# Layer normalisation beside a selective scan, softplus's sum on TensorE, and a sixth drive product on GpSimd

## The edit

- `normalise` handles the first image only. The other seven are normalised inside the scan, a slice of 512 tokens in each of the first 56 passes, in another form: with tokens on the partitions, the gate multiplied into the centring matrix, the variance from ScalarE's accumulated squares, and turned back by a product with the identity.
- The two parts of softplus are added by TensorE (two products with the identity into PSUM), and ScalarE copies the sum out; GpSimd's addition is gone.
- GpSimd makes the drive of six units in a pass, not five.
- The steps at which the groups stand are new, and `u_rep` is loaded three units ahead, not four.

```diff
-POOL_UNITS = (2, 6, 11, 15, 19)
+POOL_UNITS = (2, 6, 10, 14, 18, 22)
...
+def over_first(eng, *stages):
+    most = max(lead for lead, _ in stages)
+    for s in range(-most, NS):
+        for lead, what in stages:
+            if 0 <= s + lead < NS:
+                what(0, s + lead)
...
-                over_slices(dve, (5, add), (1, scale), (0, shift))
+                over_first(dve, (5, add), (1, scale), (0, shift))
...
-        NPREP = 7
+        NPREP = 10
-        LOW_AT = 2
-        DT_AT = (4, 6, 8)
-        CONV_AT = ((14, 14, 14), (16, 16, 16), (18, 18, 18))
-        SUM_AT = (7, 9)
-        U_AT = (8, 10)
+        LOW_AT = 1
+        DT_AT = (3, 4, 5)
+        CONV_AT = ((13, 14, 14), (15, 16, 16), (17, 18, 18))
+        SUM_AT = (7, 8, 9)
+        U_AT = (10, 12)
-        B_AT = (11, 7)
+        B_AT = (11, 13)
-        U_STORE_AT = (11, 13)
+        U_STORE_AT = (12, 14)
-        SLICE_AT, Z_AT = 15, (20, 22)
-        SUM_Y_AT, PROJECT_AT, RES_AT, OUT_STORE_AT = (0, 10), 12, 13, 14
+        SLICE_AT, Z_AT = 15, (21, 22)
+        SUM_Y_AT, PROJECT_AT, RES_AT, OUT_STORE_AT = (0, 10), 11, 12, 13
+        NORM_IN_AT, NORM_GATE_AT, CENTRE_AT, TOKENS_AT, SQUARE_AT, SCALE_AT = 5, 10, 12, 13, 14, 15
+        TURN_AT, NORM_OUT_AT, NORM_STORE_AT = 20, 21, 22
...
-                    if n % 8 == 4:
-                        load_u(*later(4, u, n, it, dr))
+                    if n % 8 == 5:
+                        load_u(*later(3, u, n, it, dr))
...  TensorE, in prep
+                    if m in SUM_AT:
+                        g = SUM_AT.index(m)
+                        pe.wait_ge(prep_out, NPREP * pn + 7 + g)
+                        pe.wait_ge(soft_step, 2 * (2 * pn + g // 2) + 2)
+                        nc.tensor.matmul(prep_ps[:, :], w["ident"][:, :], soft[:, PART[g]], start=True, stop=False)
+                        nc.tensor.matmul(prep_ps[:, :], w["ident"][:, :], dt_sb[:, PART[g]], start=False, stop=True).then_inc(prep_done, 1)
...  TensorE
+                def norm(m, p, it, dr, slicing):
+                    if m == CENTRE_AT:
+                        pe.wait_ge(norm_in, 48 * (p + 1))
+                        pe.wait_ge(centrer_gated, p + 1)
+                        if slicing:
+                            pe.wait_ge(res_ready, p - OUT_LAG + 1)
+                        else:
+                            pe.wait_ge(prep_out, NPREP * (p + 2))
+                        for j in range(NBLK):
+                            to, tok = prep_ps[:, j * C:(j + 1) * C], slice(j * P, (j + 1) * P)
+                            nc.tensor.matmul(to, nh[:, tok], gated_centrer[:, :], start=True, stop=False)
+                            mm = nc.tensor.matmul(to, nx[:, tok], w["centrer"][:, :], start=False, stop=True)
+                        mm.then_inc(centred, 1)
+                    if m == TURN_AT:
+                        pe.wait_ge(tokens_scaled, p + 1)
+                        pe.wait_ge(prep_out, NPREP * (p + 2) + 3)
+                        for j in range(NBLK):
+                            mm = nc.tensor.matmul(prep_ps[0:C, j * P:(j + 1) * P], ntok[:, j, :], w["ident"][:, :], start=True, stop=True)
+                        mm.then_inc(turned_back, 1)
...  ScalarE, in prep
+                    if m - 1 in SUM_AT:
+                        g = SUM_AT.index(m - 1)
+                        act.wait_ge(prep_done, NPREP * pn + 8 + g)
+                        nc.scalar.copy(dt_sb[:, PART[g]], prep_ps[:, :]).then_inc(prep_out, 1)
...  ScalarE, norm (waits left out here)
+                        nc.scalar.activation(gated_centrer[:, :], w["centrer"][:, :], ACT.Copy, scale=gate_now[:, 0:1]).then_inc(centrer_gated, 1)
+                        nc.scalar.copy(ntok[:, :, :], prep_ps[:, 0:NBLK * C].rearrange("p (j c) -> p j c", j=NBLK)).then_inc(tokens_out, 1)
+                            mm = nc.scalar.activation(squares[:, j, :], ntok[:, j, :], ACT.Square, accum_out=nstat[:, 0, j:j + 1])
+                        nc.scalar.activation(nstat[:, 1, :], nstat[:, 0, :], ACT.Ln, bias=neps[:, 0:1], scale=1.0 / C).then_inc(norm_step, 1)
+                        nc.scalar.activation(nstat[:, 2, :], nstat[:, 1, :], ACT.Exp, scale=-0.5).then_inc(norm_step, 1)
+                            mm = nc.scalar.activation(ntok[:, j, :], ntok[:, j, :], ACT.Copy, scale=nstat[:, 2, j:j + 1])
+                        nc.scalar.activation(nout[:, :], prep_ps[0:C, :], ACT.Identity, bias=w["lng"][:, 1:2], scale=w["lng"][:, 0:1]).then_inc(norm_out, 1)
...  GpSimd, in prep
-                        if m == SUM_AT[h]:
-                            pool.wait_ge(soft_step, 2 * (2 * pn + h) + 2)
-                            nc.gpsimd.tensor_tensor(dt_sb[:, HALVES[h]], soft[:, HALVES[h]], dt_sb[:, HALVES[h]], ALU.add).then_inc(dt_ready, 1)
```

More of the change, by code:

```diff
@@ L602, in _, with normalise @@
                 nc.scalar.mul(w["a"][:, :], w["a"][:, :], -1.0)
-def normalise(nc, d, gate):
+def normalise(nc, d, gate, w):
     RING = 8
@@ L617, in normalise @@
         one = sb("one", [C, C])
-        centrer = sb("centrer", [C, C])
-        lng = sb("lng", [C, 2])
+        centrer, lng = w["centrer"], w["lng"]
         eps = sb("ln_eps", [C, 1])
@@ L662, in load @@
                     sp.dma_start(x_in[:, r, :], d["x_tok"][b, :, s * SL:(s + 1) * SL]).then_inc(loaded[r], 16)
-                over_slices(sp, (0, load))
+                over_first(sp, (0, load))
                 sp.wait_ge(ln_set, 1)
@@ L669, in _ @@
                 for r in range(RING):
-                    sp.wait_ge(stored[r], 16 * (B * NS // RING))
+                    sp.wait_ge(stored[r], 16 * (NS // RING))
             @block.vector
@@ L743, in store, with scan @@
                     act.dma_start(xn[b, :, HALO + s * SL:HALO + (s + 1) * SL], xo[:, s % RING, :]).then_inc(stored[s % RING], 16)
-                over_slices(act, (4, square), (2, invert), (0, store))
-def scan(nc, d, w):
+                over_first(act, (4, square), (2, invert), (0, store))
+def scan(nc, d, w, gate_all):
     with ExitStack() as ctx:
@@ L768, in scan @@
         NDA, NSLOT, NHR, NHC = 4, 3, 4, 6
+        NBLK = SL // P
         dt_rep = pair("dt_rep", lambda n: sb(n, [P, 2, T]))
@@ L799, in scan @@
         res = sb("res", [C, SL])
+        nh = sb("nh", [C, SL])
+        nx = sb("nx", [C, SL])
+        gated_centrer = sb("gated_centrer", [C, C])
+        gate_now = sb("gate_now", [C, 1])
+        nstat = sb("nstat", [P, 3, NBLK])
+        neps = sb("neps", [P, 1])
+        ntok = sb("ntok", [P, NBLK, C])
+        squares = sb("squares", [P, NBLK, C])
+        nout = sb("nout", [C, SL])
         u_ps = [ctx.enter_context(nc.psum_tensor(f"u_ps{i}", [P, 2 * SL], F32)) for i in range(NSLOT)]
@@ L845, in scan @@
         out_stored = sem("out_stored")
+        norm_in = sem("norm_in")
+        centrer_gated = sem("centrer_gated")
+        centred = sem("centred_first")
+        tokens_out = sem("tokens_out")
+        norm_step = sem("norm_step")
+        tokens_scaled = sem("tokens_scaled")
+        turned_back = sem("turned_back_first")
+        norm_out = sem("norm_out")
+        norm_stored = sem("norm_stored_first")
         CARRY_AT = 10
         SKIP_AT = 3
-        NPREP = 7
+        NPREP = 10
         PART = (slice(0, SL), slice(SL, T), slice(T, T + SL))
@@ L925, in slice_of, with norm_slice @@
             return it // CHUNKS - 1, (it + 1) % CHUNKS * T
+        def norm_slice(it, dr):
+            return it // CHUNKS + 1, it * 3 % CHUNKS * T + dr * SL
         def run(eng, *tasks):
@@ L932, in ahead @@
                         if has == kind:
-                            what(m, pn, 0, pn, False)
+                            what(m, pn, 0, pn, (False, False))
             ahead("conv", 0)
@@ L941, in run, with iteration @@
             ahead("conv", 1)
-            def iteration(it, gates, slices):
+            def iteration(it, gates, slices, norms):
                 for dr in range(2):
@@ L954, in iteration @@
                             elif kind == "prep":
-                                what(m, p + 1, it + dr, 1 - dr, slices[dr])
+                                what(m, p + 1, it + dr, 1 - dr, (slices[dr], norms))
                             elif kind == "conv":
-                                what(m, p + 2, it + 1, dr, slices[dr])
+                                what(m, p + 2, it + 1, dr, (slices[dr], norms))
                             elif kind == "gate" and gates[dr]:
-                                what(m, p + 1 - OUT_LAG, it + dr, 1 - dr)
+                                what(m, p + 1 - OUT_LAG, it + dr, 1 - dr, norms)
+                            elif kind == "norm" and norms:
+                                what(m, p, it, dr, slices[dr])
                             elif kind == "slice" and slices[dr]:
-                                what(m, p - OUT_LAG, it, dr)
+                                what(m, p - OUT_LAG, it, dr, norms)
                     for kind, what in tasks:
@@ L967, in run @@
```

(108 more changed lines are left out.)

16 lines of the change are left out of this document (8 added, 8 removed).

## The computation

```python
x  = residual + gamma * h * a                    # h: convolved activations, a: gate
mu, var = xh.mean(-1), xh.var(-1)                # over the 96 channels of a token
xn = (xh - mu) * rsqrt(var + 1e-05) * ln_g + ln_b
def mamba(x_seq):
    x, z = split(x_seq @ W_in)                   # 192 channels each
    x = silu(causal_conv(x, conv_w, conv_b))     # four taps
    proj = x @ W_xproj
    dt = softplus(proj[..., :6] @ W_dt + b_dt)
    Bm, Cm = proj[..., 6:22], proj[..., 22:]
    h = exp(dt * A) * h + dt * Bm * x            # 16 states a channel, step by step
    y = einsum('bds,bs->bd', h, Cm) + x * D
    return y * silu(z) @ W_out
out = mamba(x_seq) + flip(mamba(flip(x_seq)))
```

## Where the time went without the edit

| | before |
|---|---|
| median time | 5626.34 us |
| profiled execution, its time | 5622.07 us |
| its span | 5620.2 us |
| VectorE busy | 5265.8 us (94%) |
| GpSimd busy | 4899.0 us (87%) |
| TensorE busy | 4417.3 us (79%), weight loads 1176.0 us |
| ScalarE busy | 3184.7 us (57%) |
| granted TensorE clock, mean | 0.753 |

### Its profile

One profiled execution on the slowest core, in us unless ns is written; L12 is line 12 of the kernel. 1 busy time (PEld: TensorE's weight loads), 2 busy tenths in 40 slices (PEclk: granted clock), 3 DMA queues, 4 the chain that ended last, 5 costly groups with the idle time before them and its releaser, 6 DMA issues. The chain is left out here.

```text
span 5620.2 us, 74988 instructions
## 1 busy us (share of the span) xinstructions
PE 4417.3 (79%) x17412; PEld 1176.0 (21%) x17412; DVE 5265.8 (94%) x3821; ACT 3184.7 (57%) x5221; POOL 4899.0 (87%) x2361
## 2 busy tenths in 40 slices
PE   6878577778878787788887887878778887788887
PEld 4553111111111111111111111111111111111111
DVE  5556499999999999999999999999999999999997
ACT  2237455555555566555666555665555566655564
POOL 0020299999999999999999999999999999999998
PEclk9999776667777777777777777777777777777777
DMA  2238555556656556666656665666665665666666
GB/s 75 76 92 241 164 189 184 186 183 200 212 191 202 196 196 197 207 193 209 191 194 196 204 204 198 196 196 197 202 208 189 206 194 194 198 206 198 205 193 200
DMA packets 365955, 1062.74 MB, mean 189 GB/s; under 512 B 71396, under 2 KB 119926, under 8 KB 315340
## 3 DMA queue, kind: packets, MB, share of 16 engines
q1 hardware_dynamic: 355724, 1045.89, 57.8%
q10 hardware_dynamic: 8064, 14.16, 0.8%
q0 software_dynamic: 1984, 1.06, 0.1%
HBM read 849.20 MB, written 211.63 MB: 189 GB/s over the span
## 5 line engine op out<-in xcount | busy, mean ns | idle before, releaser
L1464 POOL TENSOR_TENSOR hc<-hring,c_rep 128x1024 f32<-128x1024 f32 x1541 | 3599.4, 2358 | 73.1 <-DVE hring L1419 69.6
L1419 DVE TENSOR_TENSOR_SCAN hring<-decay,carry,u_ps 128x1024 f32<-128x1024 f32 x1221 | 2833.8, 2346 | 0.0
L1170 PE MATMUL u_ps<-stack_b,w_spread 48*128 48x512 bf16 x2442 | 992.4, 495 | 1008.6 <-DVE hring L1419 1003.7
L1401 DVE TENSOR_TENSOR u_ps<-u_ps,u_rep 128x1024 f32<-128x1024 f32 x1221 | 1491.7, 1222 | 69.0 <-DMA u_rep<-u_scr 52.9
L1295 ACT ACTIVATE decay<-dt_rep,w_a 128x1024 f32<-128x1024 f32 x1222 | 1396.4, 1145 | 221.2 <-DVE hring L1419 208.1
L1188 PE MATMUL y_ps<-hc,w_gather 128*32 128x512 f32 x6144 | 1131.2, 818 | 0.0
L1295 ACT ACTIVATE u_ps<-dt_rep,w_a 128x1024 f32<-128x1024 f32 x322 | 359.3, 1116 | 1104.2 <-DVE hring L1419 1103.9
L1451 POOL TENSOR_TENSOR drive_p<-u_rep,b_rep 128x1024 f32<-128x1024 f32 x322 | 759.5, 2359 | 10.7 <-DMA u_rep<-u_scr 10.7
L1419 DVE TENSOR_TENSOR_SCAN hring<-u_ps,carry,drive_p 128x1024 f32<-128x1024 f32 x321 | 755.7, 2354 | 0.0
L1170 PEld LDWEIGHTS u_ps<-stack_b,w_spread 48*128 48x128 bf16 x2442 | 144.8, 100 | 2371.0 <-DVE hring L1419 2166.7
L1211 PE MATMUL prep_ps<-xn,w_conv 128*128 128x512 f32 x792 | 476.6, 749 | 27.2 <-DMA xn<-xn_scr 25.5
(11 more groups left out here) (148 smaller groups left out, 4044.3 us busy)
## 6 DMA issues: line engine op xcount, KB each, us to landing
dt_rep<-dt_scr SPq DMA_DIRECT2D x194, 1024.0 KB, 5.9
u_rep<-u_scr SPq DMA_DIRECT2D x194, 1024.0 KB, 8.0
c_rep<-bc_scr SPq DMA_DIRECT2D x260, 512.0 KB, 4.9
b_rep<-bc_scr SPq DMA_DIRECT2D x130, 512.0 KB, 4.3
xn<-xn_scr SPq DMA_DIRECT2D x132, 384.0 KB, 5.4
y_scr<-y_sb SPq DMA_DIRECT2D x768, 64.0 KB, 2.0
xn<-xn_scr SPq DMA_DIRECT2D x132, 256.0 KB, 4.7
dt_scr<-dt_sb SPq DMA_DIRECT2D x260, 128.0 KB, 2.1
```

The source lines that it names most:

```text
L1170: mm = nc.tensor.matmul(u_ps[nv % NSLOT][:, sl], w["spread"][:, q, :], upper(stack_b[drv][:, sl]), start=True, stop=True)
L1401: nc.vector.tensor_tensor(slot[:, :], slot[:, :], u_rep[r][:, b, :], ALU.mult).then_inc(drive_ready, 1)
L1419: nc.vector.tensor_tensor_scan(hring[nv % NHR][:, ::step], factor[:, ::step], term[:, ::step], carry[:, drv, nv:nv + 1], ALU.mult, ALU.add ...
L1464: nc.gpsimd.tensor_tensor(hc[nv % NHC][:, :], hring[nv % NHR][:, :], c_rep[q][:, :], ALU.mult).then_inc(c_applied, 1)
```

## On the chip

Run time stayed within half a per cent, down by 0.42%.

The kernel with the change takes 5604.43 us (median of 7 runs, 5589.99 to 5609.47) against 5626.34 us before (7 runs): a ratio of 0.9958, 95% interval 0.9948 to 0.9967. Forecast was 5450 us, from 5422 to 5515.

The account below looks back on a forecast made before the run. It took VectorE to bound the scan, with the normalisation alone on the path ahead of it. Its terms summed as 5626 - 119 - 74 + 20 = 5453 us; it predicted 5450 us, range 5422 to 5515.

Parts of the forecast that it names:

- Normalisation, 119 us off: Ahead of the scan: 156 us for 64 slices, 2.1 us a slice; 56 slices fewer save about 119 us.
- VectorE one drive fewer a pass, 1.15 us, 74 us in all: In the scan: VectorE loses one of 19 drives a pass, some 1.15 us net of overlap, 74 us over 64 passes.
- GpSimd keeps up: In the scan: GpSimd gains a drive but loses additions of 3.6 us together, 1.2 us less, so it keeps up.
- TensorE's work grows by 8 to 15 us a pass, against 14.6 us of slack: In the scan: additions 6.1 to 12.3 us, normalisation products 3 to 4, less 0.8, against 14.6 us waiting for slots.
- More work raises the clock rather than blocks: TensorE in the scan: granted clock rose from 0.57 to 1.00 after a fully busy stretch, so more work should raise it.
- Late products cost VectorE 0.3 us a pass, 20 us: In the scan: single late products in TensorE's fixed order cost VectorE 0.3 us a pass, 20 us.
- The strongest way to the other side: additions at the low clock starve the scan, 2.4 us a pass longer: In the scan: low-clock additions and crowded order lengthen a pass by 2.4 us, about 5660 us; chance of slower 0.05.

## Looking back

### Why the prediction was wrong

The main cause of the outcome: in the new order TensorE waits at step 11 for VectorE's gate product (0.4 us) and then runs the output projection ahead of the spread product that VectorE needs next, for the drive of unit 19. Behind 2.4 us of idle time TensorE's granted clock falls from 1.00 to 0.50, mostly in the middle of the projection, so the projection is late and slow. VectorE stalls 1.55 us in each of 56 passes, and then often again behind the normalisation's products: 158 us of idle time in these passes. With nothing changed but the place of the gate product, ahead of VectorE's scan instead of behind it, the kernel took 5518.11 us against 5604.43, and the stall was gone. With the order kept and four products with a zero matrix filling TensorE's idle time, it took 5530.88 us, and the stall was 0.37 us.

- *Normalisation, 119 us off.* Right: it takes 34.1 us in place of 156, and the first scan starts 122.4 us earlier.
- *VectorE one drive fewer a pass, 1.15 us, 74 us in all.* Right: where VectorE waits for nothing, a pass takes 76.15 us before and 75.01 with the new work, 1.14 less, or 73 us over 64 passes. Little of it is seen, as the waits use it up: of some 9 us in the first eight passes 1.0 is left (666.37 us against 667.35), with TensorE's products late there too, 6 us of idle time in 11 short waits.
- *GpSimd keeps up.* Right as far as the profile shows: VectorE's waits in the scan are for TensorE, 168.8 us on the page. The 8.6 us ahead of scans that use GpSimd's drive have no releaser there.
- *TensorE's work grows by 8 to 15 us a pass, against 14.6 us of slack.* The sum was right. The additions took 501 us, 7.7 a pass, and the twelve products of the normalisation 327 us, 5.8 in each of 56 passes, where 3 to 4 had been estimated; less the 0.8 of a spread product that is some 12.7. Slack was left: TensorE still waited 510.8 us for the scan's slots, 1003.7 before.
- *More work raises the clock rather than blocks.* The mean rose, from 0.753 to 0.817, and that was no protection. The average hid where it falls: behind the idle time at the gate, just ahead of the most crowded steps. The Trainium skill, "TensorE: Matmul & The Clock Gate", Part 1, says that half rate is the default state and that activity releases the throttle; the trace agrees, with 1.00 before the wait of 2.22 us, 0.50 from 3028 us on, and 1.00 again at 3038. With the idle time filled by the zero products the clock stayed at 1.00 over the projection, and the kernel was 73.5 us faster.
- *Late products cost VectorE 0.3 us a pass, 20 us.* This is the step that failed: waits, nearly all for TensorE, cost 3.15 us a pass in the passes with a gate, and some 180 us in all (173 in 55 of them, 8 in the first eight, 2 behind the last gate, less 4 that the kernel before has). That explains the miss. I compared sums over a pass and did not follow the order around the projection. With unit 18 given to GpSimd and the projection moved to step 11, the chain scan, gate, projection (1.9 us), spread product is longer than the scan of VectorE that covers it by 0.36 us even at the full clock. The kernel before with that order alone took 5656.32 us against 5625.82, with a stall of 0.40 us in every pass. The other 1.2 us of the stall come from the half clock, for which the prediction had no term at this place.
- *The strongest way to the other side: additions at the low clock starve the scan, 2.4 us a pass longer.* A pass did grow by 1.94 us, through the wait for the gate above all. How much the additions bring to it is open: with them back on GpSimd, five drives there and the order kept, the kernel took 5606.44 us, and the waits cost 108 us in place of 180; but there another wait of TensorE had come in. With the normalisation back ahead of the scan it took 5648.46 us, so that move, worth 122 us at the start, brings 44.

The account of the profiled pair: -122.4 at the start, -73 by VectorE's work, +180 by waits for TensorE, together the -15.6 us of the span within 1 us.

### What to carry to other kernels

Where engines run a fixed order, look at each place in which one engine waits for another's product and ask what stands behind it in the queue; a sum of busy time over a pass does not show it. A short product that another engine waits for goes ahead of a long one of the same engine if its operands are there: here 0.4 us moved ahead of 2.3 us was worth 86 us. The price of a wait is read against a pass that has none, since idle time alone leaves out the lost overlap: 3.15 us against 2.8 here. Read the granted clock at the place of the wait, not as a mean.

### What was not expected of the hardware

- TensorE's clock fell to 0.50 some 1 us behind an idle time of 2.22 us and stayed there for 9 us, though TensorE was busy in every us of them. The projection then took up to 3.66 us against 1.89.
- Products with a matrix of zeros kept the clock at 1.00 over the projection in 56 of 56 passes: 1.99 us of them, and the kernel 73.5 us faster.
- A stretch behind a wait was slow where the clock ahead of it was fast. In the kernel before with the earlier projection the clock ahead of the wait was 1.00 in 28 of 56 passes, TensorE came to the gate late, waited 0.29 us on the mean, and projected in 1.90 us. With the change the clock there was 1.00 in all 56, TensorE came early, waited 2.36 us and took 2.83. That the fast clock brought it there early is argued, not shown by a run.
